# In-projection with 128 and 64 contraction rows, and segments taken ahead of other products

### What does this kernel compute?

```python
h = tokens_ref(x)                        # 512 x 192
u = layernorm(h)
zxbcdt = u @ W_in.T                      # 192 -> 384 (z) + 512 (x, B, C) + 6 (dt)
xBC = silu(conv4(xBC) + conv_b)          # causal, per channel, within an image
dt = softplus(dt + dt_bias)
x, B, C = split(xBC)                     # 384, 64, 64
Y = ssd(x * dt, A * dt, B, C)            # C B^T, masked, times exp(segment sums)
y = (Y + x * D) * silu(z)
y = y * rsqrt(mean(y * y) + 1e-5) * norm_w
h = h + y @ W_out.T
h = h + experts(layernorm(h))
```

### Which lines change?

The features of `uT` and of `win` lie as 128 and 64 rows; the 64 low rows are held twice, on partitions 0 to 63 and 64 to 127. The second turn product is therefore made twice, into the two column halves of the PSUM tile, by plain products with the identity. Each output chunk of a half is one product of 128 rows (`high`) and one of 64 rows (`low`); the low products of two chunks stand side by side, on the two row halves. The gate products are mixed among the second half's chunks, dt of the first half and one gate product stand ahead of the second turn, segments 0 and 1 ahead of the C B products and segment 2 ahead of the turns of x. VectorE multiplies tile 2 by dt ahead of the first `mix`. `win` comes in four transfers.

```diff
--- before.py
+++ after.py
@@ -99,7 +99,7 @@
 
         cst = sb("cst", [P, C_N])
         vec = sb("vec", [P, V_N])
-        win = sb("win", [DH, 2, 2 * DI + 2 * DS + NH])
+        win = sb("win", [P, 2, 2 * DI + 2 * DS + NH])
         wout = sb("wout", [P, DI // P, D])
         ws = sb("ws", [P, 2, QW])
         b2 = sb("b2", [P, D])
@@ -394,7 +394,10 @@
             for t in range(0, KT, 2):
                 pixels(t, 1)
             sp.dma_start(cst[:], const_d).then_inc(consts_loaded, 16)
-            sp.dma_start(win[:], win_d).then_inc(win_loaded, 16)
+            sp.dma_start(win[0:DH, 0], win_d[:, 0]).then_inc(win_loaded, 16)
+            sp.dma_start(win[DH:P, 0], win_d[0:P - DH, 1]).then_inc(win_loaded, 16)
+            for half in range(2):
+                sp.dma_start(win[half * KB:(half + 1) * KB, 1], win_d[P - DH:DH, 1]).then_inc(win_loaded, 16)
             sp.dma_start(wout[:], wout_d).then_inc(wout_loaded, 16)
             sp.dma_start(ws[:], ws_d).then_inc(router_loaded, 16)
             for q in range(QUADS):
@@ -581,7 +584,7 @@
                 act.wait_ge(u_turned, half + 1)
                 cols = HALF[half]
                 for k in range(2):
-                    act.activation(uT[0:DH, k, cols], ps[0:DH, LN1[half][k], cols], ACT.Copy).then_inc(uT_ready[half], 1)
+                    act.activation(uT[:, k, cols], ps[:, LN1[half][k], cols], ACT.Copy).then_inc(uT_ready[half], 1)
 
             first_shift(0)
             for t in range(KT):
@@ -912,8 +915,8 @@
 
             times_dt(0)
             times_dt(1)
+            times_dt(2)
             mix(0)
-            times_dt(2)
             mix(1)
             times_dt(3)
             mix(2)
@@ -1203,65 +1206,100 @@
                                                cols + i % 2 * P:cols + (i % 2 + 1) * P], u[:, i, part_cols], ident)
                 last.then_inc(turned, 1)
 
-            ln1_parts = (slice(0, DH), slice(DH, D))
-
-            def project_xbc(n, half):
+            def turn_doubled(half, cols):
+
+                for i in (2 * half, 2 * half + 1):
+                    pe.wait_ge(u_ready, i + 1)
+                    c = slice(cols + i % 2 * P, cols + (i % 2 + 1) * P)
+                    pe.transpose(ps[:, LN1[half][0], c], u[:, i, 0:P], ident)
+                    for r in (slice(0, KB), slice(KB, P)):
+                        last = mm(ps[r, LN1[half][1], c], u[:, i, P:D], ident, start=True, stop=True, tile_position=(0, r.start))
+                last.then_inc(u_turned, 1)
+
+            def chunk(n):
 
                 c = (n + 3) % NC4
-                cols = HALF[half]
-                if half and n < NC4 - 1:
-                    pe.wait_ge(conv_ready, n + 1)
+                return ps[:, c], slice(XC0 + c * P, XC0 + (c + 1) * P)
+
+            def gate_rows(c):
+                return ps[:, ZB[c]], slice(c * P, (c + 1) * P)
+
+            def high(part, half, start, stop):
+
+                bank, w = part
+                return mm(bank[:, HALF[half]], win[:, 0, w], uT[:, 0, HALF[half]], start=start, stop=stop,
+                          skip_group_check=True)
+
+            def low(part, half, upper, start, stop):
+
+                bank, w = part
+                r = slice(upper * KB, (upper + 1) * KB)
+                return mm(bank[:, HALF[half]], win[r, 1, w], uT[r, 1, HALF[half]], start=start, stop=stop,
+                          skip_group_check=True, tile_position=(upper * KB, 0))
+
+            def project_dt(half):
+
                 for k in range(2):
                     pe.wait_ge(uT_ready[half], k + 1)
-                    last = mm(ps[:, c, cols], win[:, k, XC0 + c * P:XC0 + (c + 1) * P], uT[0:DH, k, cols],
-                              start=(k == 0), stop=(k == 1))
-                last.then_inc(xbc_ready, 1)
-
-            def project_dt(half):
-
-                for k in range(2):
-                    pe.wait_ge(uT_ready[half], k + 1)
+                    r = slice(0, P if k == 0 else KB)
                     for i in (2 * half, 2 * half + 1):
-                        last = mm(ps[i * QW:(i + 1) * QW, 4, 0:P], win[:, k, DI:DI + QW],
-                                  uT[0:DH, k, i * P:(i + 1) * P], start=(k == 0), stop=(k == 1),
+                        last = mm(ps[i * QW:(i + 1) * QW, 4, 0:P], win[r, k, DI:DI + QW],
+                                  uT[r, k, i * P:(i + 1) * P], start=(k == 0), stop=(k == 1),
                                   skip_group_check=True, tile_position=(0, i * QW))
                 return last
-
-            def project_z(c, half):
-
-                cols = HALF[half]
-                for k in range(2):
-                    last = mm(ps[:, ZB[c], cols], win[:, k, c * P:(c + 1) * P], uT[0:DH, k, cols],
-                              start=(k == 0), stop=(k == 1))
-                if half:
-                    last.then_inc(z_ready, 1)
 
             pe.wait_ge(consts_loaded, 16)
             pe.wait_ge(csc_ready, 1)
             token_squares(1)
-            turn(0, u_ready, ln1_parts, LN1[0], u_turned)
+            turn_doubled(0, 0)
             pe.wait_ge(b1_loaded, 16)
             for f in range(FC):
                 last = pe.transpose(ps[:, 0, f * NE:(f + 1) * NE], b1r[:, f * P:(f + 1) * P], ident[0:NE, 0:NE])
             last.then_inc(b1_turned, 1)
-            pe.wait_ge(win_loaded, 16)
-            project_xbc(0, 0)
+
+            pe.wait_ge(win_loaded, 64)
+            pe.wait_ge(uT_ready[0], 1)
+            high(chunk(0), 0, True, False)
+            pe.wait_ge(uT_ready[0], 2)
             pe.wait_ge(b1_ready, 1)
-            for n in range(1, NC4):
-                project_xbc(n, 0)
-            turn(1, u_ready, ln1_parts, LN1[1], u_turned, TOKENS // 2)
+            low(chunk(0), 0, 0, False, True).then_inc(xbc_ready, 1)
+            low(chunk(1), 0, 1, True, False)
+            high(chunk(1), 0, False, True).then_inc(xbc_ready, 1)
+            high(chunk(2), 0, True, False)
+            low(chunk(2), 0, 0, False, True).then_inc(xbc_ready, 1)
+            low(chunk(3), 0, 1, True, False)
+            high(chunk(3), 0, False, True).then_inc(xbc_ready, 1)
+
+            pe.wait_ge(h_ready, TILES)
             project_dt(0)
+            high(gate_rows(1), 0, True, False)
+            turn_doubled(1, TOKENS // 2)
             project_dt(1).then_inc(dt_projected, 1)
-            project_xbc(0, 1)
+
+            pe.wait_ge(conv_ready, 1)
+            high(chunk(0), 1, True, False)
+            low(chunk(0), 1, 1, False, True).then_inc(xbc_ready, 1)
+            low(gate_rows(0), 0, 0, True, False)
             pe.wait_ge(dt_copied, 1)
             pe.transpose(ps[:, 4, P:2 * P], part[:, 0:P], ident).then_inc(dt_turned, 1)
-            project_xbc(1, 1)
-            project_xbc(2, 1)
-            project_xbc(3, 1)
-            for c in range(DC):
-                project_z(c, 0)
-            for c in range(DC):
-                project_z(c, 1)
+            pe.wait_ge(conv_ready, 2)
+            high(chunk(1), 1, True, False)
+            low(chunk(1), 1, 0, False, True).then_inc(xbc_ready, 1)
+            low(gate_rows(1), 0, 1, False, True)
+            high(gate_rows(0), 0, False, True)
+            pe.wait_ge(conv_ready, 3)
+            high(chunk(2), 1, True, False)
+            low(chunk(2), 1, 1, False, True).then_inc(xbc_ready, 1)
+            low(gate_rows(2), 0, 0, True, False)
+            high(chunk(3), 1, False, False)
+            low(chunk(3), 1, 1, False, True).then_inc(xbc_ready, 1)
+            low(gate_rows(0), 1, 0, False, False)
+            high(gate_rows(2), 0, False, True)
+            high(gate_rows(0), 1, False, True).then_inc(z_ready, 1)
+            high(gate_rows(1), 1, False, False)
+            low(gate_rows(1), 1, 1, False, True).then_inc(z_ready, 1)
+            low(gate_rows(2), 1, 0, False, False)
+            high(gate_rows(2), 1, False, True).then_inc(z_ready, 1)
 
             def segments(i):
 
@@ -1317,6 +1355,10 @@
                               start=(c == 0), stop=(c == DC - 1))
                 last.then_inc(out_projected, 1)
 
+            pe.wait_ge(adt_ready, 1)
+            segments(0)
+            pe.wait_ge(conv_ready, NC4 + 1)
+            segments(1)
             pe.wait_ge(conv_silu_ready, 2)
             for i in range(TILES):
                 for b in range(2):
@@ -1324,14 +1366,10 @@
                     last = mm(ps[b * SEQ:(b + 1) * SEQ, 3, i * SEQ:(i + 1) * SEQ], acc[0:DS, 3, t], Ct[0:DS, t],
                               start=True, stop=True, skip_group_check=True, tile_position=(0, b * SEQ))
             last.then_inc(cb_ready, 1)
-            pe.wait_ge(conv_ready, NC4 + 1)
-            pe.wait_ge(adt_ready, 1)
-            segments(0)
-            segments(1)
+            segments(2)
             pe.wait_ge(conv_silu_ready, NC4 + 1)
             turn_x(0)
             turn_x(1)
-            segments(2)
             segments(3)
             turn_x(2)
             turn_x(3)
```

### What does the profiler show before the change?

The page is one execution under the profiler, slowest core; times in us unless marked ns, Lnnn a source line. Parts: engine busy times, 40 slices in busy tenths (PEclk is TensorE's granted clock), DMA queues, the critical chain, the costliest instruction groups (busy, mean ns, idle before and its releaser), DMA issues.

```text
span 126.6 us, 2483 instructions
## 1 busy us (share of the span) xinstructions
PE 116.8 (92%) x902; PEld 93.3 (74%) x902; DVE 66.1 (52%) x226; ACT 51.3 (40%) x134; POOL 39.9 (32%) x66
## 2 busy tenths in 40 slices
PE   5997899999999999998889999999999999999930
PEld 2324555977877876997667559998999999999930
DVE  1289991642798974969651867358033123201130
ACT  4144433621558999233212673005522541551300
POOL 7200000220494910001420008781754462333150
PEclk9999999999999999999999999999999999999995
DMA  3999999999999999996003002485742201100010
GB/s 66 375 396 400 348 338 294 261 327 311 316 310 300 317 291 273 294 290 180 1 15 114 0 0 53 119 77 132 165 87 42 51 17 31 47 8 0 4 45 10
DMA packets 13287, 21.23 MB, mean 168 GB/s; under 512 B 1752, under 2 KB 9290, under 8 KB 13274
## 3 DMA queue, kind: packets, MB, share of 16 engines
q1 hardware_dynamic: 11978, 18.95, 49.2%
q0 software_dynamic: 1152, 1.93, 8.5%
q10 hardware_dynamic: 144, 0.17, 0.9%
HBM read 19.51 MB, written 1.97 MB: 170 GB/s over the span
## 4 chain that ended last, share of the span: by engine, by line
PE 81%; DVE 8%; DMA 4%; issue 2%; POOL 1%; SPq 1%; ACT 0%; POOLq 0%
PE ps L1417 13%; PE ps L1404 8%; PE ps L1152 7%; PE ps L1387 6%; PE ps L1216 6%; PE ps L1408 5%; DVE arena L766 5%; PE ps L1368 5%; DMA arena<-wtok_dram 4%; PE ps L1234 4%; PE ps L1103 4%; PE ps L1376 3%; PE ps L1288 2%; PE ps L1273 2%; PE ps L1316 2%; PE ps L1202 2%
## 5 line engine op out<-in xcount | busy, mean ns | idle before, releaser
L699 ACT ACTIVATE arena<-ps,b 128x128 f32<-128x128 f32 x48 | 13.3, 375 | 27.9 <-PE ps L1408 27.9
L452 POOL TENSOR_TENSOR rstd<-var,minus_half 128x2 f32<-128x2 f32 x8 | 5.6, 699 | 45.0 <-DVE var L788 23.5
L1417 PE MATMUL ps<-w,arena 128*128 128x192 f32 x96 | 17.0, 328 | 0.0
L1072 DVE SCALAR_TENSOR_TENSOR arena<-ps,arena 128x192 f32<-128x192 f32 x8 | 3.3, 418 | 25.3 <-PE ps L1417 21.5
L1417 PEld LDWEIGHTS ps<-w,arena 128*128 128x128 f32 x96 | 15.4, 190 | 0.2
L1152 PE MATMUL ps<-arena 128*128 128x193 f32 (+1 forms) x64 | 13.1, 342 | 1.3 <-DVE arena L766 1.3
L1152 PEld LDWEIGHTS ps<-arena 128*128 128x128 f32 (+1 forms) x64 | 10.2, 189 | 5.3 <-DVE arena L766 3.8
L766 DVE SCALAR_TENSOR_TENSOR arena<-arena,vec 128x192 f32<-128x192 f32 (+1 forms) x31 | 12.5, 418 | 1.7 <-ACT arena L565 0.9
L512 POOL DMA_INDIRECT out<-arena,tok_w x8 | 8.0, 1005 | 16.7 <-DVE arena L1072 16.7
L497 POOL DMA_INDIRECT arena<-expert_rows,tok_u x8 | 7.9, 984 | 13.2 <-DVE tok_u L999 11.1
L1404 PE MATMUL ps<-xr,w1a 128*128 128x128 f32 x96 | 12.0, 275 | 0.0
(11 more groups left out here) (183 smaller groups left out, 184.7 us busy)
## 6 DMA issues: line engine op xcount, KB each, us to landing
w<-w_dram SPq DMA_DIRECT2D x9, 576.0 KB, 12.7
w1a<-w1a_dram SPq DMA_DIRECT2D x9, 384.0 KB, 11.0
arena<-wtok_dram SPq DMA_DIRECT2D x7, 480.0 KB, 7.1
w1b<-w1b_dram SPq DMA_DIRECT2D x18, 96.0 KB, 11.4
arena<-xT_dram SPq DMA_DIRECT2D x6, 256.0 KB, 8.8
win<-win_dram SPq DMA_DIRECT2D x1, 676.5 KB, 11.6
token_base<-h SPq DMA_DIRECT2D x4, 96.5 KB, 3.2
expert_rows<-u SPq DMA_DIRECT2D x1, 384.0 KB, 2.6
```

Of the source, the lines that this page charges most:

```text
L699: last = act.activation(hT[:, j % 2, f * P:(f + 1) * P], ps[:, l1_bank(j, f), l1_cols(f)], ACT.Gelu, bias=bias[:, f:f + 1])
L1417: last = mm(ps[:, 4 + j % 2, 0:D], hT[:, j % 2, f * P:(f + 1) * P], w2[:, expert(j), f], start=(f == 0), stop=(f == FC - 1))
```

### How fast was the old version?

| | us |
|---|---|
| median of 3 runs (128.33 to 128.60) | 128.5 |
| profiled execution, its own time | 128.47 |
| span of its trace | 126.6 |
| TensorE busy (matmul) | 116.8 |
| VectorE busy | 66.1 |
| ScalarE busy | 51.3 |
| GpSimd busy | 39.9 |

### What was expected?

The closed chain of ScalarE and VectorE, not TensorE, was taken to set the end: about 0.55 us back against 0.6 us lost, so no change, 128.5 us, range 127.9 to 129.1.

### Faster or slower?

The kernel now needs 2.3% more time.

| | before | after |
|---|---|---|
| median, us | 128.48 | 131.5 |
| range, us | 128.33 to 128.60 | 131.37 to 131.58 |
| ratio to before, 95% interval | | 1.0234 [1.0217, 1.0252] |
| span of the trace, us | 126.6 | 129.8 |
| TensorE busy, us | 116.8 | 117.1 |

The change costs 3.0 us. TensorE is busy as long as before, though the in-projection was to take less of its time.

What follows compares the result with a forecast made beforehand.

Steps and rivals of the forecast that it cites:

- That a late head goes through to the end: ScalarE and VectorE from the last taps through convolution, silu, decays, mixes and gating: a closed chain, passing on any delay at its head.
- The size of that delay, about 0.6 us: Second turn behind a dt and a gate product, itself 0.3 us longer: copies, dt and second half's first chunk 0.6 us later.
- Seven pairs of 64-row products, side by side on the two row halves, and fourteen full products in about 9.9 us: In-projection on TensorE: about 0.55 us per 256-column pair, in all about 9.9 us in place of about 12.8.
- the doubled turns, for which 0.3 us each had been counted: Two turns on TensorE: doubling the low rows gives back about 0.6 us, the second turn being about 0.3 us longer.
- TensorE ahead of the chain by 2 us: TensorE would finish the gate products some 2 us earlier, then wait for the convolution's silu and the mask.
- About 0.55 us given back by the late moves: Tile 2's dt multiplication (0.56 us) leaves the row of mixes for an idle gap; gated sums stop waiting for TensorE: 0.55 us back.
- The 0.15 us between VectorE's adds and the gated sums: Gated sums, which TensorE reached 0.15 us after VectorE's adds ended, would no longer wait for TensorE.
- The rival named in the prediction: Pairs and doubled turns overlap less, or second turn's copies come 1.1 us late, carried to the end: 129.0 us; slower given 0.30.

### Why was the prediction wrong?

No change was predicted, 128.5 us within 127.9 to 129.1. The kernel took 131.5 us. Below, what is late is counted from the first token products after the patch weights, against the kernel before.

**The main cause.** TensorE hands on late what the closed chain of ScalarE and VectorE (softplus of dt, convolution, silu, decays, mixes, gating) waits for: dt and the first and the last chunk, of 128 output features, of the second half's tokens. And its time in the in-projection, which was to pay for that, hardly falls: about 12.2 us where 12.8 stood. Softplus ends 2.90 us later, the last silu 3.67, and the first gated sums start 2.84 us later. The two parts of the change are about additive: the new row layout in the old order took 130.12 us, the new order with the old 96-row layout 129.96 us, 1.6 and 1.4 us over before, 3.0 together.

**That a late head goes through to the end: right, but it is not the only late path.** It was said that the chain behind dt has no gap, so a delay at its head would go through. With the new layout in the old order and like products put together (64-row next to 64-row, 128-row next to 128-row), TensorE's gate products ended only 0.20 us late, softplus and the last silu 1.89; the gated sums started 1.53 us late, waiting for VectorE, and the kernel took 129.90 us against 128.5. So the delay went through, less 0.36 us that the way behind silu had in hand. Against the same layout with the products not put together that freed 1.26 us on TensorE, but the time only went from 130.12 to 129.90 us, and the intervals of the two overlap.

In the changed kernel TensorE's own path is as late. Its gate products end 1.80 us late. Behind them the moved segments make it wait for VectorE's mask of the C B products, with the turns of x behind that wait; in the three other kernels with these moves the gated sums were 0.85 us later than the gate products. 1.80 and 0.85 are 2.65 of the 2.84 us measured, so, as an estimate, taking the delay off ScalarE's chain alone would have gained some 0.2 us. Putting the second half's turn back in front of dt and the gate product brought both paths forward, softplus by 1.19 us and the gate products by 0.76, and the kernel from 131.5 to 130.52 us.

**The size of that delay, about 0.6 us: the step that failed.** It was 2.9 us at softplus. The layout makes 1.7 of it: the first turn takes 1.17 us where it took 0.48, the second 1.13 where it took 0.44, dt and the second half's first chunk, whose last tap ScalarE makes ahead of softplus, 0.4 more together, and the first half's four chunks only 0.07 less. The order makes 1.2: the gate product in front of the second turn takes 0.63 us, dt in two pieces 0.07 more than in one, and the turn's copies, which dt of the first half used to cover, hold TensorE 0.46 us. That wait stood in no term of the prediction.

**Seven pairs of 64-row products, side by side on the two row halves, and fourteen full products in about 9.9 us: the mis-sized term behind it.** They took about 12.2 (seven pairs at 0.63; fourteen products at 0.43, and 0.20 more for nine that follow another shape), against 12.8 before. The prediction had read a pair of 512 columns at 1.06 us as an overlap that is not complete. The overlap is complete, 0.43 us for a second pair in a row of 256 columns; the later layer's 1.06 fits twice that for 512 columns, 0.86, and one change of shape, 0.20. Here almost every pair pays the change twice, once going in and once on the full product behind it. A change between full tiles and column halves, about 0.15 us, stretched the doubled turns, for which 0.3 us each had been counted and 0.7 was measured. The Trainium skill, TensorEngine Tiling (Array Packing), Key Properties, says that a change of tiling mode drains TensorE; by that rule each change has a price, and the trace agrees, with 0.20 us at a granted clock of 1.00. That the wait is a drain, and not only a weight load that isn't taken ahead, was not separated: loads of about 0.19 us each and an idle stretch of 0.33 us under "issue" stand at almost every change.

**TensorE ahead of the chain by 2 us: wrong.** The gate products ended 1.80 us later, and the prediction overlooked a second entry to the chain: ScalarE's last tap of the last chunk. With gate products in front of that chunk, the silu ended 3.67 us late where softplus was 2.90 late, 0.77 more. With the new order on the old layout it was 0.84 more; with the new layout in the old order, none.

**About 0.55 us given back by the late moves: near, but on one of two paths only.** The moves put segments 0 and 1 ahead of the C B products, segment 2 ahead of the turns of x, and tile 2's multiplication by dt ahead of the first mix. In the changed kernel the path from silu to the gated sums is 0.83 us shorter than before. In the new layout in the old order with like products together, without the moves, it was already 0.36 shorter, so about 0.47 is left to the moves, as an estimate, and the late last chunk used the 0.83 up: 2.90 + 0.77 - 0.83 = 2.84. On TensorE the same moves cost 0.85 us: the kernel before with them alone took 129.4 us against 128.46, as TensorE, which ends last there, waits 0.6 us for the mask in front of segment 2 and turns x later. The three moves were not tried one by one. The 0.15 us between VectorE's adds and the gated sums, read as a wait for TensorE, had little to give: after the change, where the sums do wait for VectorE, they still start 0.13 us behind the adds.

**The rival named in the prediction.** It had the copies of the second turn 1.1 us late and the closed chain carrying that to the end, 129.0 us. The copies came 2.63 us late (39.18 against 36.22 us in the traces, each from the common start) and 131.5 us was measured: the mechanism was there, more than twice the size. Of its other half, the doubled turns did take more than counted, but pairs that overlap less than in the later layer are not what happened; both pay for the change of shape, and the pairs here pay it more often for their length. TensorE has no wait after the change that could be one for the four transfers of `win`, and the granted clock was 0.991 against 0.987 of full over the span, so neither explains the loss.

### What carries over to other kernels?

Row-tiled pairs are worth most in runs: put the pairs together and the full products together, and charge each change of shape at what the trace shows between such runs, not as a poorer overlap. In runs the gate products took 4.7 us where 5.2 stood before, though that kernel as a whole was still 1.4 us slower. Before filling an engine's idle time with other work, find every product that a closed chain on other engines waits for, the first and the last, and put nothing in front of them. Then look for a second path that ends close to the first: taking the delay off one alone gains only the distance between them. A reordering that helps behind a late chain can cost by itself, so time it alone as well.

### What did the hardware show that was not expected?

Two 64-row products of 256 columns on the two row halves take 0.43 us when another pair stands before them, and so does a single 64-row product behind one on the same row half, so the overlap of a pair is complete. A change between 128-row and 64-row products, either way, adds 0.20 us to the 0.43. Between full tiles and column halves in the turn it is similar: a turn product behind column-half products takes 0.26 us in place of 0.11.
